# First norm moved into the value and attention stage of a two-layer block, with other shapes for the value matmul and the row sums

## The diff under test

`_p1_ln1` is gone. Its sixteen tiles run inside `_p3_attn`, in one program order with the values and the first projection. The `x` tiles go through the buffer of the raw feed-forward weights, the normalised tiles through the buffer of the exponentials and the transposes through the accumulator of the values. GpSimd's queue loads `wv` first, then the 256 columns of `wq` and `wk` that the first two pairs need, and the rest behind the norm; `x` tiles from the fifth on wait for `wv`. In `vsb` each pair of heads now has 129 columns: 64 of the first head, a column of ones, 64 of the second. A step has two matmuls for values in place of four, of 65 and of 128 columns, each with a result bank of its own, and a row sum stands on one partition (64 or 63). Two DMAs per block spread the sums from there to the 64 partitions of their head, and `invert` moves from the block's first step to its fifth, in place, just ahead of `scale`, which has two halves.

```diff
-def _p1_ln1(ctx, s, xn1, wt, wv, w_in):
...
 def _p3_attn(ctx, s, xn1, wt, wv, wo, attn, ivr):
...
+    VW = NT * NPAIR * 129
...
+        wst = es.enter_context(nc.sbuf_tensor(f"s{s}_wst", [128, 2 * U], F32))
-        vsb = es.enter_context(nc.sbuf_tensor(f"s{s}_vsb", [128, NT * D], BF16))
+        vsb = es.enter_context(nc.sbuf_tensor(f"s{s}_vsb", [128, VW], BF16))
...
+        def xbuf(i):
+            return wst[:, (i % 4) * D:(i % 4) * D + D]
+        def xn1t(i):
+            return pt[:, (i % 2) * D:(i % 2) * D + D]
+        def xtp(i):
+            return acc[:, (i % 2) * 512:(i % 2) * 512 + 512].bitcast(BF16)
...
         @blk.sync
+            def load_x(i):
+                if i == 4:
+                    sp.wait_ge(wv_in, 16)
+                if i >= 4:
+                    sp.wait_ge(xnd, i - 3)
+                sp.dma_start(xbuf(i), dr["x"][s, i * 128:(i + 1) * 128, :]
+                             ).then_inc(x_in[i % 4], 16)
+            def load_w(k):
+                if k < 2:
+                    sp.wait_ge(xnd, NT)
...
+            def move_sums(b):
+                sp.wait_ge(taken, 2 * b + 2)
+                if b >= 1:
+                    sp.wait_ge(nrm, 3 * b)
+                for h in range(2):
+                    sp.dma_start(ivr[64 * h:64 * h + 64, 1024:1536],
+                                 bass.AP(ivr, (64 - h) * S + h * 512,
+                                         [[S, 1], [0, 64], [1, 512]])).then_inc(moved, 16)
+            for i in range(NT):
+                load_x(i)
             if s == 0:
+                load_w(0)
+            for j in range(65):
+                if j % 2 == 0 and j:
+                    move_sums(j // 2 - 1)
+                if s == 0 and j < 63:
+                    load_w(j + 1)
...
         @blk.gpsimd
+            g.dma_start(wv.rearrange("p (dc he) -> p dc he", dc=DC),
+                        dr["wv_t"][:].rearrange("(dc p) he -> p dc he", p=128)
+                        ).then_inc(wv_in, 16)
+            load_qk(0, 256, wqk_a)
+            g.memset(bass.AP(vsb, 64, [[VW, 128], [129, NT * NPAIR]]), 1.0)
...
+            load_qk(256, D, wqk_b)
...
         @blk.tensor
-                for part in range(2):
+                for h in range(2):
                     if kt == 0 and t >= 16:
-                        t_.wait_ge(taken, 2 * (t // 16 - 1) + part + 1)
-                    for h in range(2):
-                        v0 = kt * D + (2 * p + h) * 64
-                        ins = t_.matmul(acc[64 * h:64 * h + 64, part * 512:(part + 1) * 512],
-                                        one16[:, 0:64] if part else vsb[:, v0:v0 + 64],
-                                        exps(t)[:, h * 512:(h + 1) * 512],
-                                        start=(kt == 0), stop=(kt == NT - 1))
-                    ins.then_inc(av)
+                        t_.wait_ge(taken, 2 * (t // 16 - 1) + h + 1)
+                    v0 = (kt * NPAIR + p) * 129
+                    rows, v0, v1 = (128, v0 + 1, v0 + 129) if h else (65, v0, v0 + 65)
+                    t_.matmul(acc[0:rows, h * 512:(h + 1) * 512], vsb[:, v0:v1],
+                              exps(t)[:, h * 512:(h + 1) * 512],
+                              start=(kt == 0), stop=(kt == NT - 1)).then_inc(av)
...
-            for m in range(64):
-                if m == 32:
-                    t_.wait_ge(w_in[1], 16)
-                project(0, m)
-                if m % 8 == 5 and m >= 8:
-                    sum_squares(m // 8 - 1)
-            t_.wait_ge(w_in[2], 16)
-            for tt in range(NT):
-                values(tt)
...
+            for i in range(NT + 5):
+                if i < NT:
+                    transpose(i)
+                if i % 4 == 1 and i >= 5:
+                    t_.wait_ge(cp, i - 1)
+                    if i == 5:
+                        t_.wait_ge(wqk_a, 32)
+                    for m in range(4 * (i - 5), 4 * (i - 5) + 16):
+                        project(0, m)
+                if i == 2:
+                    t_.wait_ge(wv_in, 16)
+                if 2 <= i < NT + 2:
+                    values(i - 2)
+                if i % 4 == 3 and i >= 7:
+                    sum_squares((i - 7) // 2)
+                    sum_squares((i - 7) // 2 + 1)
+            for m in range(8):
+                project(1, m)
...
         @blk.vector
             def take(b):
                 if b >= 1:
-                    v.wait_ge(nrm, 2 * b)
-                for part in range(2):
-                    v.wait_ge(av, 2 * (16 * b + 15) + part + 1)
-                    v.tensor_copy(ivr[:, part * 512:(part + 1) * 512],
-                                  acc[:, part * 512:(part + 1) * 512]).then_inc(taken)
+                    v.wait_ge(nrm, 3 * b)
+                    v.wait_ge(moved, 32 * b)
+                for h in range(2):
+                    v.wait_ge(av, 2 * (16 * b + 15) + h + 1)
+                    rows = 128 if h else 65
+                    v.tensor_copy(ivr[0:rows, h * 512:(h + 1) * 512],
+                                  acc[0:rows, h * 512:(h + 1) * 512]).then_inc(taken)
 
             def invert(b):
-                v.wait_ge(taken, 2 * b + 2)
-                v.reciprocal(ivr[:, 1024:1536], ivr[:, 512:1024]).then_inc(nrm)
+                v.wait_ge(moved, 32 * b + 32)
+                v.reciprocal(ivr[:, 1024:1536], ivr[:, 1024:1536]).then_inc(nrm)
 
             def scale(b):
                 p, qb = b // 4, b % 4
-                v.wait_ge(nrm, 2 * b + 1)
-                v.tensor_tensor(attn[:, p * S + qb * 512:p * S + qb * 512 + 512],
-                                ivr[:, 0:512], ivr[:, 1024:1536], ALU.mult).then_inc(nrm)
+                v.wait_ge(nrm, 3 * b + 1)
+                for h in range(2):
+                    r = slice(64 * h, 64 * h + 64)
+                    v.tensor_tensor(attn[r, p * S + qb * 512:p * S + qb * 512 + 512],
+                                    ivr[r, h * 512:(h + 1) * 512], ivr[r, 1024:1536],
+                                    ALU.mult).then_inc(nrm)
...
+            for i in range(NT + 5):
+                if i < NT:
+                    stats(i)
+                if 1 <= i <= NT:
+                    x_copy(i - 1)
+                if i < NT:
+                    offset(i)
+                if 3 <= i < NT + 3:
+                    v_evac(i - 3)
+                if i % 4 == 2 and i >= 6:
+                    qk_evac((i - 6) // 2)
+                    qk_evac((i - 6) // 2 + 1)
...
             for t in range(0, T + 5):
...
-                if t % 16 == 0 and t:
-                    invert(t // 16 - 1)
...
                 if t % 16 == 4 and t > 16:
+                    invert(t // 16 - 1)
                     scale(t // 16 - 1)
```

More of the change, by code:

```diff
@@ L118, in _seq @@
     nc = ctx.nc
-    w_in = [nc.alloc_semaphore(f"s{s}p1_{n}_in") for n in ("wq", "wk", "wv", "wo")]
     with (
@@ L129, in _seq @@
                 wv = attn[:, DC * D:2 * DC * D]
-                _p1_ln1(ctx, s, xn1, xqfm, wv, w_in)
-                _p3_attn(ctx, s, xn1, xqfm, wv, wo, attn, ivfm, w_in)
+                _p3_attn(ctx, s, xn1, xqfm, wv, wo, attn, ivfm)
             _p4_proj_ln(ctx, s, attn, wo, xqfm, ivfm)
         _p5_ffn(ctx, s, xqfm, ivfm)
-def _p1_ln1(ctx, s, xn1, wt, wv, w_in):
[L137 to L232, removed]
@@ L235, in _p3_attn @@
-def _p3_attn(ctx, s, xn1, wt, wv, wo, attn, ivr, w_in):
+def _p3_attn(ctx, s, xn1, wt, wv, wo, attn, ivr):
     nc, dr, sb = ctx.nc, ctx.dr, ctx.sb
@@ L242, in sem @@
         return ctx.sem(f"p3_{name}")
+    wqk_a, wqk_b, wv_in, wo_in = [nc.alloc_semaphore(f"s{s}p3_{n}_in")
+                                  for n in ("wqk_a", "wqk_b", "wv", "wo")]
+    x_in = [sem(f"x_in{b}") for b in range(4)]
+    stat, pw, off = sem("stat_step"), sem("rsqrt_done"), sem("offset_done")
+    xnd, tr, cp = sem("x_normed"), sem("x_transposed"), sem("x_copied")
+    moved = sem("sums_moved")
     ones_m = sem("ones_set")
@@ L260, in _p3_attn @@
     with contextlib.ExitStack() as es:
+        wst = es.enter_context(nc.sbuf_tensor(f"s{s}_wst", [128, 2 * U], F32))
         if s == 0:
-            wst = es.enter_context(nc.sbuf_tensor("wst", [128, 2 * U], F32))
             wr8 = es.enter_context(nc.sbuf_tensor("wr8", [128, U], I8))
@@ L266, in _p3_attn @@
         qk = es.enter_context(nc.sbuf_tensor(f"s{s}_qk", [128, 4 * S], BF16))
-        vsb = es.enter_context(nc.sbuf_tensor(f"s{s}_vsb", [128, NT * D], BF16))
+        vsb = es.enter_context(nc.sbuf_tensor(f"s{s}_vsb", [128, VW], BF16))
+        st = es.enter_context(nc.sbuf_tensor(f"s{s}_lnst", [128, 2 * 20], F32))
         pt = es.enter_context(nc.sbuf_tensor(f"s{s}_pt", [128, 4 * 1024], BF16))
@@ L277, in _p3_attn, with lncol @@
         scp = (sc0, sc1)
+        def xbuf(i):
[4 more added lines that the diff above has]
+            return acc[:, (i % 2) * 512:(i % 2) * 512 + 512].bitcast(BF16)
+        def lncol(i, c, n=1):
+            return st[:, (i % 2) * 20 + c:(i % 2) * 20 + c + n]
         def qbuf(p):
```

(133 more changed lines are left out.)

## The program it belongs to

```python
def layer(x):                       # x: (16, 2048, 1024) float32
    xn = layernorm(x)
    q = einsum('bsd,hde->bhse', xn, wq)          # 16 heads of 64
    k = einsum('bsd,hde->bhse', xn, wk)
    v = einsum('bsd,hde->bhse', xn, wv)
    p = softmax(einsum('bhse,bhte->bhst', q, k) / 8)
    att = einsum('bhst,bhte->bhse', p, v)
    x = x + layernorm(merge_heads(att) @ wo.T)
    return x + layernorm(bit_ffn(layernorm(x), w1, conv_w, w2))
```

## Where the time went without the edit

| | before |
|---|---|
| time, median of 3 | 2968.27 us (2966.47 to 3024.82) |
| the profiled execution's own time | 2964.34 us |
| its span | 2962.8 us |
| TensorE (PE) busy | 2560.0 us, 86% |
| VectorE (DVE) busy | 1845.4 us, 62% |
| ScalarE (ACT) busy | 1838.9 us, 62% |
| from 1500 to 1550: PE, DVE busy, granted clock | 15.18, 34.36, 0.50 |
| from 1550 to 1600: PE, DVE busy, granted clock | 31.24, 15.01, 0.68 |
| from 1600 to 1650: PE, DVE busy, granted clock | 50.00, 18.41, 1.00 |
| from 1700 to 1900: PE, DVE busy, granted clock | 197.22, 87.54, 1.00 |
| from 200 to 400: PE, DVE busy, granted clock | 197.21, 130.54, 1.00 |
| `invert`: one reciprocal of 128x512 | 3346 ns, 64 of them |
| `take`: one copy of 128x512 | 685 ns, 128 of them |
| load of a 512 KB tile of x, issue to landing, median | 9.2 us |
| load of 1024 KB of raw weights, issue to landing, median | 6.6 us |

### One profiled run, no edit

The page is one execution under the profiler, slowest core; times in us unless marked ns, Lnnn a source line. Parts: engine busy times, 40 slices in busy tenths (PEclk is TensorE's granted clock), DMA queues, the critical chain, the costliest instruction groups (busy, mean ns, idle before and its releaser), DMA issues. The chain is left out here.

```text
span 2962.8 us, 41976 instructions; the slowest of 8 cores (2944.3 to 2962.8 us)
## 1 busy us (share of the span) xinstructions
PE 2560.0 (86%) x13666; PEld 951.5 (32%) x13666; DVE 1845.4 (62%) x2759; ACT 1838.9 (62%) x1816; POOL 205.2 (7%) x261
## 2 busy tenths in 40 slices
PE   2799999999875979998728999999998759899987
PEld 1332222222222434443313322222222224344433
DVE  5346666777586778888453334434443868788884
ACT  2058888888844755654120588888898447555531
POOL 1000000222311000000010000000000210000000
PEclk9999999999987999999958999999999879999998
DMA  9313323443443311111181000000000333112111
GB/s 202 64 57 104 107 105 106 130 135 130 146 131 102 119 43 63 66 65 64 70 200 29 1 1 1 1 1 1 1 1 22 128 106 122 36 65 65 64 64 71
DMA packets 70129, 221.50 MB, mean 75 GB/s; under 512 B 5792, under 2 KB 5920, under 8 KB 69664
## 3 DMA queue, kind: packets, MB, share of 16 engines
q1 hardware_dynamic: 49792, 159.57, 16.7%
q0 software_dynamic: 20128, 59.25, 7.4%
HBM read 194.16 MB, written 41.94 MB: 80 GB/s over the span
## 5 line engine op out<-in xcount | busy, mean ns | idle before, releaser
L598 ACT ACTIVATE s_pt<-s_sc,s_bnd 128x1024 bf16<-128x1024 f32 x1024 | 1125.8, 1120 | 130.5 <-PE s_sc L406 73.0
L904 PE MATMUL s_hp<-s_xqfm,s_w1g 128*128 128x512 bf16 x2048 | 473.4, 386 | 39.2 <-DMA s_w1g<-w1q 17.8
L939 PE MATMUL s_fps<-s_w2q,s_gact 128*128 128x512 fp8e4 x2048 | 458.8, 384 | 22.9 <-DVE s_gact L1072 13.7
L366 PE MATMUL s_qkp<-s_xn,s_xqfm 128*128 128x512 bf16 x1024 | 394.0, 405 | 35.8 <-DVE s_bnd L482 26.3
L420 PE MATMUL s_avp<-s_pt,s_vsb 128*64 128x512 bf16 x2048 | 416.6, 403 | 8.1 <-DVE s_ivfm L510 2.4
L406 PE MATMUL s_sc<-s_qk 64*128 64x512 bf16 x2048 | 400.0, 386 | 10.7 <-DVE s_vsb L502 2.3
L420 PE MATMUL s_avp<-s_pt,s_one 128*64 128x512 bf16 x2048 | 394.0, 380 | 11.8 <-DVE s_ivfm L510 11.8
L1154 ACT ACTIVATE s_gact<-s_hb,cb_sb,cw_sb 128x512 bf16<-128x512 bf16 x256 | 187.5, 803 | 305.4 <-DVE s_hb L999 305.4
L939 PEld LDWEIGHTS s_fps<-s_w2q,s_gact 128*128 128x128 bf16 x2048 | 201.7, 99 | 271.4 <-issue 37.6
L904 PEld LDWEIGHTS s_hp<-s_xqfm,s_w1g 128*128 128x128 fp8e4 x2048 | 197.7, 99 | 275.0 <-issue 58.1
L510 DVE COPY s_ivfm<-s_avp 128x512 f32<-128x512 f32 x128 | 82.4, 685 | 274.4 <-PE s_avp L420 274.4
(11 more groups left out here) (119 smaller groups left out, 2297.8 us busy)
## 6 DMA issues: line engine op xcount, KB each, us to landing
wst<-w_t SPq DMA_DIRECT2D x64, 1024.0 KB, 6.6
s_w1g<-w1q SPq DMA_DIRECT2D x64, 512.0 KB, 3.3
s_xint<-x SPq DMA_DIRECT2D x32, 512.0 KB, 9.2
s_xb<-x SPq DMA_DIRECT2D x32, 512.0 KB, 4.3
x2scr<-s_xb SPq DMA_DIRECT2D x32, 512.0 KB, 2.9
s_x2b<-x2scr POOLq DMA_DIRECT2D x16, 1024.0 KB, 5.8
out<-s_x2b POOLq DMA_DIRECT2D x32, 512.0 KB, 3.3
s_w2q<-w2q SPq DMA_DIRECT2D x2, 4096.0 KB, 20.1
```

What stands on the lines that cost most here:

```text
L366: ins = t_.matmul(bank(n), wt[:, c0:c0 + 128], xn1[:, dc * S + nb * 512:dc * S + (nb + 1) * 512], start=(dc == 0), stop=(dc == DC - 1))
L598: a.activation(exps(t), scp[t % 2][:], AF.Exp, bias=small(p, 13)).then_inc(ex)
L904: ins = t.matmul(hps[h][:, (c - 2 * h) * 512:(c - 2 * h + 1) * 512], w1g[:, w0:w0 + 128], xqfm[:, x0:x0 + 512], start=(dc == 0), stop=(dc ...
L939: ins = t.matmul(fps[:, f0:f0 + 512], gact[:, g0:g0 + 128], w2q[:, c * D + nb * 512:c * D + (nb + 1) * 512], start=(c == 0), stop=(c == HC ...
```

## Measured

New time over old: 1.0974, so slower.

The changed kernel is slower: 1.0974 times the time before, with a 95% interval of 1.0942 to 1.1006. Its median is 3343.39 us (3254.33 to 3444.72, 4 runs) beside 2967.37 us (2961.98 to 3024.82, 4 runs). That median lies among executions in which one die ran at a lower clock; the ratio and all that follows rest on undisturbed ones, such as the profiled one with 3254.33 us.

A forecast was written before the change was run, and what follows sets the result against it. The prediction took TensorE to bound the attention steps. It summed 112 us from value matmuls, less 20 and 5, to 87, plus 86 at the start, to 173 us gained: 2795 us, range 2735 to 2865.

The forecast's parts named there:

- The moves of the sums: The DMAs spreading row sums in attention: 5 us taken back, for the DMA behind each sequence's last block.
- the strongest alternative: Attention: moves landing after 9.2 us hold up VectorE, TensorE waits some 6 us per block; 3106 us; slower at 0.04.
- The value matmuls: Attention steps: two full matmuls behind the projection save 0.12 us per step, about 2.0 per block, 112 in all.
- The first sequence's attention: 56 us less, with 20 us back because weights, `invert` and longer `scale` stand before VectorE's next evacuation.
- The start: First load to first exponential: 163 us becomes 120 with TensorE setting the pace; 43 us per sequence, 86 in all.
- Behind the attention: After each sequence's last attention block: 5 us in all taken back for the DMA there.

## Afterwards

### Why the prediction was wrong

The main cause of the slowdown is the wait of VectorE for the DMAs that spread the row sums. They read all 64 rows from one partition and land 7.0 us after their issue, while `invert`, which needs them, comes in the block's fifth step. With `invert` and `scale` moved five steps further down VectorE's order, and nothing else changed, the kernel took 2892.68 us in its profiled execution where the change took 3254.33, and 0.9727 times the time before (0.9686 to 0.9769). With these DMAs and that wait alone put into the kernel before, it took 3257.07 us. With the DMAs left out of the changed kernel and `invert` in its place, 2880.60 us.

Point by point:

- **The moves of the sums** (these DMAs). This is the step that failed. The sum put 5 us on them in all, for the last block of each sequence, and nothing on the other blocks, as if the sums were always there when `invert` comes, four steps or 4.3 us after `take`. They landed after 7.0. A late landing stood as the strongest alternative, priced from a 9.2 us landing at 6 us of TensorE's time per block and 3106 us in all, and a slower kernel was given 0.04. Its mechanism is what happened, and at 3254 us it was priced too low. In the first sequence VectorE waits 5.4 us in a block, TensorE 6.2 us for the evacuation behind it, and then steps of 1.93 us in place of 1.08, at a granted clock of 0.50, follow until some 6.6 us after it resumed, which adds about 2.7 us. In a block of the second sequence that was read, TensorE waits 3.9 us, and some two steps are slow. Blocks of 20.1 us became 27.2 and 23.8, the two attention stages 223 and 101 us longer. The drop of the clock was in no term, the alternative's price included.
- **The value matmuls.** This held for a step: 0.12 us less was predicted for two full matmuls behind the projection, which were to save a change of array shape. A step fell from 1.20 to 1.08 us, and from the projection to the values, where the shape used to change, 0.23 us passed in place of 0.32. Shape and number of the matmuls changed together, so their parts were not told apart. Fifty-six us per sequence were predicted; once the wait was out of the way the second sequence's attention fell from 628.0 to 581.7 us, by 46. With the wait in place the shorter steps only made TensorE wait longer: in this stage it stood 106.5 us in all waiting for VectorE's squares of the projection, and 45.3 us in the kernel before with the moves alone, which lost 75 us there where the whole change lost 101.
- **The first sequence's attention.** 56 us less, and 20 back for VectorE, were predicted: 36 us off. With the wait moved it took 643.0 us on the slowest core and 610 to 626 on the others, beside 628.3 before, so little is won there. VectorE's order is the reason that the traces point to: on the slowest core TensorE waited 27.2 us in this stage for the copies of `take`, which now stand behind inversion, scaling and weights, and 7.2 us in the kernel before. With the moves left out altogether and `invert` in its place, the same three ahead of the next evacuation made TensorE wait up to 3 us for it. An order that holds up neither was not tried.
- **The start.** 43 us per sequence were predicted; 21.5 and 28.2 came, and this gain is there in every kernel with the joined norm. The term was mis-sized: the estimate of 120 us let TensorE set the pace, but TensorE is busy for only 94.2 of the second sequence's 136.3 us, and 26.5 us pass from the start of the last tile's norm to the first exponential. In the trace the norm on ScalarE waits for statistics from VectorE, which waits 44.1 us for the value matmuls and has the next tile's statistics behind that wait; this was read and not tested.
- **Behind the attention.** In place of 5 us in all for the DMAs of the last blocks, 10.7 and 4.8 us came in the two sequences; with the moves left out these stretches were back at 683.0 and 676.9 us, where the kernel before had 688.8 and 679.9.

With the wait moved, the gain is 69 to 93 us by the interval of its ratio (0.9769 and 0.9686 of some 2966 us), where 173 had been predicted: of the sign forecast, and about half its size. On the slowest core it is made up of 50 us at the start, 46 in the second attention, 15 lost in the first and 10 lost behind the two.

### What to carry to other kernels

When work is moved from a fast engine to a DMA, ask what stands behind the wait in the consumer's program order, and put the wait behind everything that the bottleneck engine needs next; here five steps in VectorE's order were worth 362 us. Price a DMA by its access pattern and not only by its bytes: here the same 128 KB landed in 7.0 us from one partition and in 2.3 us from 64. Add to the price of a stall the slow steps that follow it.

### What the runs showed of the hardware

Two DMAs of 128 KB, 64 rows of 2 KB each, landed in 7.0 us (median) when every row was read from a single partition, and in 2.3 us when the rows came from 64 partitions. The Trainium skill ("SBUF — State Buffer", section "Door 1: The DMA port swizzle") says that a transfer's bandwidth depends on how many of 16 ports its partitions reach, with about 27.2 GB/s for one port. An estimate from that page is 131,072 bytes / 27.2 GB/s = 4.8 us through one port; the difference of the two landings, 4.7 us, is close to it, though the faster landing holds some time of transfer as well. No run here shows the port itself.

The granted clock was 0.50, the 1.2 GHz level, from 492 to 496, when TensorE had resumed after a wait of 6.2 us, and 0.89 from 496 to 500. In the kernel with the wait moved, cores 6 and 7 also showed a third value in a stretch without long stalls. Stretches of that kernel, first the slowest core, then core 0 (columns as above):

```profile
165.00:265.00 100.00, 97.57 (x380) 26.82 (x385) 63.57 (x66) 83.73 (x76) 0.55 (x1) 0.81 0.52 104
...
165.00:265.00 100.00, 95.01 (x427) 28.87 (x433) 72.81 (x72) 91.46 (x86) 0.55 (x1) 0.98 0.61 132
```

At 0.81, between the two levels, 76 exponentials get through, at 0.98 86. The slowest core's first attention was 17.5 us longer than core 0's (643.0 and 625.5 us). At the start of the first attention, 0.81 also showed on four cores of the changed kernel, on six with the moves left out and on two with rows from their own partitions; all eight cores of the kernel before, and of that kernel with the moves alone, were granted 1.00 from 200 to 210. So the clock was lower on some cores of each kernel with the joined norm and the full-array value matmuls. What set it was not tried. It is small beside the 362 us that moving the wait gave back.
